# Guard values picked up later than they are sent, weights loaded one by one, release in two parts, and an early start on the last block's tiles

### What does this kernel compute?

```python
xn = (x - mu) / jnp.sqrt(var + LN_EPS) * gamma
q = xn @ Wq
k, v = jnp.split(xn @ Wkv, 2, axis=-1)
q = apply_rotary(q, cos, sin) * DHEAD ** (-0.5)
k = apply_rotary(k, cos, sin)
kt = jnp.einsum('bhnd,hde->bhne', k, W_bilinear)
sim = jnp.einsum('bhid,bhjd->bhij', q, kt)
attn = jax.nn.softmax(sim, axis=-1)
out = jnp.einsum('bhij,bhjd->bhid', attn, v)       # then @ Wo
x = _layernorm(x + out @ Wo)
x_prev = x shifted by one row
xr = mu_r * x + (1.0 - mu_r) * x_prev
xk = mu_k * x + (1.0 - mu_k) * x_prev
r = sigmoid(xr @ W_r.T)
k = square(relu(xk @ W_k.T))
x = _layernorm(x + r * (k @ W_v.T))
```

### What was edited?

- The job `ch` is split: `nd` (SyncE alone) sends the maxima to DRAM and fetches them back in all partitions, and `ch` (VectorE, GpSimd) takes them up some jobs later. In START the guard of quad g-2 is taken up inside quad g; the last two are taken up among the value jobs.
- The last guard is sent ahead of the loads of the feed-forward weights and taken up inside the first feed-forward block. Of these loads one is started at `ffn` and three more inside the `wo` jobs.
- The token shift is one subtraction on GpSimd (all four blocks) and two fused multiply-adds on VectorE; it was two products and two fused multiply-adds on VectorE, and in the last block one product each on ScalarE and GpSimd.
- `release` keeps the copies and the reciprocal; the eight small copies that spread it are in `spread`, two units later, and `scale` comes two units later too.
- The last feed-forward block starts its first four `wo` tiles on seven of eight chunks before the last attention output is scaled, and its first four `k` tiles go chunk by chunk together.
- Gaps and the start of the feed-forward blocks in the plan are shifted slightly, and a slot of the feed-forward counts 1/3.0 of a unit (was 1/2.95).

```diff
@@ -110,32 +110,42 @@
-                11: [("n", "q0", g)], 13: [("ch", g)]}
+                11: [("n", "q0", g)], 13: [("nd", g)]}
     def row_guard(nt):
-        return {3: [("sq", "q", 2 * nt)], 4: [("n", "q", 2 * nt), ("sq", "q", 2 * nt + 1)],
-                6: [("n", "q", 2 * nt + 1)], 8: [("ch", NQD + nt - 1)]}
-    start += quad(0)
-    for g in range(1, NQD):
-        start += weave(quad(g), guard(g - 1))
-    first += weave([("v", tt, 1) for tt in range(NTC)], guard(NQD - 1))
+        return {2: [("sq", "q", 2 * nt)], 4: [("n", "q", 2 * nt), ("sq", "q", 2 * nt + 1)],
+                6: [("n", "q", 2 * nt + 1)], 8: [("nd", NQD + nt - 1)]}
+    start += quad(0) + weave(quad(1), guard(0))
+    for g in range(2, NQD):
+        extra = guard(g - 1)
+        extra[10] = [("ch", g - 2)]
+        start += weave(quad(g), extra)
+    extra = guard(NQD - 1)
+    extra[4] = [("ch", NQD - 2)]
+    extra[16] = [("ch", NQD - 1)]
+    first += weave([("v", tt, 1) for tt in range(NTC)], extra)
     for nt in range(1, NNT):
         items = []
         for qd in range(NQD):
             it = ITEMS.index(("q", qd, nt))
             items += [("e", it), ("o", it)]
-        first += weave(items, row_guard(nt - 1) if nt > 1 else {})
+        extra = row_guard(nt - 1) if nt > 1 else {}
+        if nt > 2:
+            extra[7] = [("ch", NQD + nt - 3)]
+        first += weave(items, extra)
     first += [("gap", 3.0), ("sq", "q", 6), ("gap", 1.0), ("n", "q", 6), ("sq", "q", 7),
-              ("gap", 1.0), ("n", "q", 7), ("ffn",), ("gap", 2.0), ("ch", NQD + 2)]
+              ("gap", 1.0), ("n", "q", 7), ("ch", NQD + 1), ("nd", NQD + 2), ("ffn",)]
     def ffn(j, gaps):
         jobs = [("wo", j, h, tt) for h in range(2) for tt in range(4)]
-        jobs += [("gap", 3.0 * gaps), ("ln2", j), ("gap", 3.0 * gaps)]
+        jobs += [("gap", 3.0 * gaps), ("ln2", j), ("gap", 4.0 * gaps)]
+        if j == 0:
+            jobs.append(("ch", NQD + 2))
         jobs += [("t", j, ch) for ch in range(NCH)]
-        jobs += [("gap", 3.0 * gaps)]
+        jobs += [("gap", 2.0 * gaps)]
         jobs += [("k", j, dm) for dm in range(NCH)]
-        jobs += [("gap", 3.0 * gaps)]
+        jobs += [("gap", 2.0 * gaps)]
...
@@ -143,7 +153,7 @@
-        first += [("until", 128.0 * (j + 1) + 10.0)] + ffn(j, 1)
+        first += [("until", 128.0 * (j + 1) + 12.0)] + ffn(j, 1)
...
@@ -159,7 +169,7 @@
-    return 2.75 if job[0] in ("v", "e", "o", "n") else 2.95
+    return 2.75 if job[0] in ("v", "e", "o", "n") else 3.0
...
@@ -440,7 +448,7 @@
-                elif kind == "ch":
+                elif kind == "nd":
...
@@ -552,13 +560,15 @@
-                    for i in range(2, 6):
-                        load_wf(i)
+                    load_wf(2)
                 elif kind == "wo":
                     _, j, h, tt = job
                     if h == 1:
                         deviation(16 + 8 * j + tt)
-                    if tt == 3 and j > 0:
+                    if j == 0:
+                        if 4 * h + tt in (1, 4, 6):
+                            load_wf({1: 3, 4: 4, 6: 5}[4 * h + tt])
+                    elif tt == 3:
...
@@ -569,15 +579,18 @@
-                elif kind == "t" and job[1] == NNT - 1:
+                elif kind == "t":
                     _, j, ch = job
                     i = INDEX[job]
+                    yt = YTB[i % 2]
                     g.wait_ge(t_ev, i + 1)
-                    if ch >= 2:
+                    g.wait_ge(t_c0, i + 1)
+                    if i >= 2:
                         g.wait_ge(t_d, 2 * i - 2)
-                    g.tensor_scalar(out=TM2[ch % 2][1][:], in0=YTB[i % 2][:, 1:513],
-                                    scalar1=MURC[:, ch:ch + 1], op0=ALU.mult,
-                                    scalar2=None).then_inc(t_mp, 1)
+                    if ch < 2 and j > 0:
+                        g.wait_ge(k_sq, 8 * j)
+                    g.tensor_tensor(out=TMIX[i % 2][:], in0=yt[:, 1:513], in1=yt[:, 0:512],
+                                    op=ALU.subtract).then_inc(t_m1, 1)
...
@@ -604,7 +617,7 @@
-                if u % NTC == 4 and u >= NTC:
+                if u % NTC == 6 and u >= NTC:
...
@@ -652,9 +665,6 @@
-                    if job[1] == NNT - 1:
-                        s.mul(out=TM2[job[2] % 2][0][:], in_=bank(job),
-                              mul=MUKC[:, job[2]:job[2] + 1]).then_inc(t_ma, 1)
...
@@ -859,30 +863,16 @@
-                    if ch == 0 and 0 < j < NNT - 1:
-                        v.wait_ge(k_sq, 8 * j)
-                    for x, mu in enumerate((MUKC, MURC)):
-                        if j == NNT - 1:
-                            continue
-                        if i > 0:
-                            v.wait_ge(t_d, 2 * i - 1 + x)
-                        v.tensor_scalar_mul(out=TMIX[x][:], in0=yt[:, 1:513],
-                                            scalar1=mu[:, ch:ch + 1]).then_inc(t_m1, 1)
                     v.wait_ge(t_c0, i + 1)
                     v.tensor_copy(out=PRV[:, ch:ch + 1], in_=yt[:, 512:513]).then_inc(t_p0, 1)
                     if ch == 0 and j > 0:
                         v.wait_ge(k_mm, 8 * j)
                         v.wait_ge(r_mm, 8 * j)
-                    for x, (mu1, dst) in enumerate(((MUKC2, XK), (MURC2, XR))):
-                        if j < NNT - 1:
-                            v.wait_ge(t_m1, 2 * i + x + 1)
-                            mixed = TMIX[x]
-                        else:
-                            v.wait_ge(t_mp if x else t_ma, ch + 1)
-                            mixed = TM2[ch % 2][x]
+                    v.wait_ge(t_m1, i + 1)
+                    for mu, dst in ((MUKC, XK), (MURC, XR)):
                         v.scalar_tensor_tensor(
-                            out=dst[:, 512 * ch:512 * ch + 512], in0=yt[:, 0:512],
-                            scalar=mu1[:, ch:ch + 1], in1=mixed[:], op0=ALU.mult,
+                            out=dst[:, 512 * ch:512 * ch + 512], in0=TMIX[i % 2][:],
+                            scalar=mu[:, ch:ch + 1], in1=yt[:, 0:512], op0=ALU.mult,
...
@@ -924,6 +914,9 @@
+            def spread(blk):
...
@@ -943,7 +936,10 @@
+                if u % NTC == 2 and u > NTC:
+                    spread(u // NTC - 1)
             release(NBLK - 1)
+            spread(NBLK - 1)
...
@@ -1213,7 +1213,37 @@
+            last = NNT - 1
+            tiles = [("wo", last, 0, tt) for tt in range(4)]
+            t.wait_ge(f_ntt, NBLK - 1)
+            for job in tiles:
+                wait_read_of(job)
+                wf = weights_in(8 * last)
+                for ic in range(NCH - 1):
+                    output_matmul(job, wf, ic)
+            t.wait_ge(f_ntt, NBLK)
+            for job in tiles:
+                output_matmul(job, wf, NCH - 1).then_inc(o_mm, 1)
+            keys = [("k", last, dm) for dm in range(4)]
             for job in AFTER:
+                if job in tiles or job in keys[1:]:
+                    continue
+                if job == keys[0]:
+                    for k in keys:
+                        wait_read_of(k)
+                    wf = weights_in(8 * last + 2)
+                    for cc in range(NCH):
+                        t.wait_ge(t_d, 16 * last + 2 * cc + 1)
+                        for k in keys:
+                            ins = t.matmul(bank(k), wf[:, 512 * cc + 128 * k[2]:
+                                                       512 * cc + 128 * k[2] + 128],
+                                           XK[:, 512 * cc:512 * cc + 512],
+                                           start=(cc == 0), stop=(cc == NCH - 1))
+                            if cc == NCH - 1:
+                                ins.then_inc(k_mm, 1)
+                    continue
...
```

More of the change, by code:

```diff
@@ L170, in _advance, with _segment @@
     return now
+def _segment(now):
+    return int(now // NPV) * NPV
 GROUP = {}
@@ L177 @@
     _now = _advance(_now, _job)
-    GROUP[_job] = int(_now // NPV) * NPV
+    GROUP[_job] = _segment(_now)
     for _slots in STEPS.get(_job[0], ()):
-        GROUP[_job] = int(_now // NPV) * NPV
+        GROUP[_job] = _segment(_now)
         _now += _slots / _rate(_job)
 LATE = [job for job in DURING if GROUP[job] >= NU]
-AT_GROUP = {u: [] for u in range(0, NU, NPV)}
+AT_GROUP = {u: [] for u in range(0, NU, 2)}
 for _job in DURING:
@@ L274, in build_nc @@
     XRES = [A(f"XRES{i}", [128, 512], F32, offset=196672 + 2048 * i) for i in range(4)]
-    TM2 = [[A(f"TM2{i}{x}", [128, 512], F32, offset=131072 + 4096 * i + 2048 * x)
-            for x in range(2)] for i in range(2)]
     OST = A("OST", [128, 512], F32, offset=204864)
@@ L286, in build_nc @@
     MUKC = A("MUKC", [128, 8], F32, offset=211008)
-    MURC2 = A("MURC2", [128, 8], F32, offset=211040)
-    MUKC2 = A("MUKC2", [128, 8], F32, offset=211072)
     NRM = A("NRM", [128, 20], F32, offset=211104)
@@ L376, in build_nc @@
             sem("t_mm"), sem("t_ev"), sem("t_p0"), sem("t_c0"), sem("t_m1"), sem("t_d"))
```

(30 more changed lines are left out.)

### What does the profiler show before the change?

One profiled execution on the slowest core, in us unless ns is written; L12 is line 12 of the kernel. 1 busy time (PEld: TensorE's weight loads), 2 busy tenths in 40 slices (PEclk: granted clock), 3 DMA queues, 4 the chain that ended last, 5 costly groups with the idle time before them and its releaser, 6 DMA issues.

```text
span 1118.4 us, 20164 instructions; the slowest of 8 cores (1103.5 to 1118.4 us)
## 1 busy us (share of the span) xinstructions
PE 890.4 (80%) x6184; PEld 314.8 (28%) x6272; DVE 541.8 (48%) x1053; ACT 657.0 (59%) x705; POOL 270.7 (24%) x360
## 2 busy tenths in 40 slices
PE   4899875889896483297899978899989889995394
PEld 2543321222222120022223322333323223332242
DVE  4545353232445361156644457743555664355633
ACT  3532332577674373177778877878787777880402
POOL 6315342200232231101131123031131113022531
PEclk9788866999898696598999999899999899998697
DMA  8971100000030214610040465022445204138241
GB/s 233 282 137 28 31 2 12 11 1 3 12 71 23 50 30 80 121 57 21 1 75 7 91 152 128 6 39 39 77 110 137 57 2 76 26 82 188 45 76 76
DMA packets 24907, 75.33 MB, mean 67 GB/s; under 512 B 5352, under 2 KB 10856, under 8 KB 20072
## 3 DMA queue, kind: packets, MB, share of 16 engines
q0 software_dynamic: 9536, 48.50, 22.8%
q1 hardware_dynamic: 15272, 25.54, 7.2%
HBM read 101.55 MB, written 8.39 MB: 98 GB/s over the span
## 4 chain that ended last, share of the span: by engine, by line
PE 56%; DVE 13%; issue 10%; DMA 9%; ACT 5%; POOL 3%; SPq 3%; DVEq 1%; another core or an unknown queue 0%; ACTq 0%; POOLq 0%
PE psO L1177 9%; PE psL L1187 5%; PE psA L1154 5%; PE psF L1124 4%; PE psB L1154 4%; ACT PB L688 4%; DMA nscr<-NRM 3%; PE psG L1112 3%; SPq L440 3%; DVE BNS L718 2%; PE psB L1048 2%; PE psF L1080 2%; PE psG L1080 2%; PE psG L1048 2%; DMA NRB<-nscr 2%
## 5 line engine op out<-in xcount | busy, mean ns | idle before, releaser
L688 ACT ACTIVATE PB<-psA,CVEC 128x1024 bf16<-128x1024 f32 x256 | 286.2, 1118 | 236.2 <-PE psA L1154 232.4
L688 ACT ACTIVATE PB<-psB,CVEC 128x1024 bf16<-128x1024 f32 x256 | 284.6, 1112 | 0.0
L1177 PE MATMUL psO<-PB,VT 128*64 128x512 bf16 x1024 | 168.7, 410 | 53.6 <-DVE OST L923 52.9
L1154 PE MATMUL psB<-QT,KTT 64*128 64x512 bf16 x512 | 101.8, 392 | 20.4 <-ACT PB L688 20.3
L535 POOL TENSOR_TENSOR EO<-TROT,TROT 128x512 bf16<-128x512 f32 x64 | 80.0, 1272 | 156.8 <-DVE TROT L788 156.8
L592 POOL TENSOR_TENSOR QT<-OST,RSP 128x512 bf16<-128x512 f32 x32 | 43.2, 1351 | 268.5 <-DVE RSP L931 260.0
L1187 PE MATMUL psL<-PB,ONES 128*32 128x256 bf16 x2048 | 106.5, 286 | 0.0
L1154 PE MATMUL psA<-QT,KTT 64*128 64x512 bf16 x512 | 103.4, 400 | 3.9 <-ACT KTT L648 2.1
L1177 PEld LDWEIGHTS psO<-PB,VT 128*64 128x64 bf16 x1024 | 38.5, 110 | 154.8 <-issue 154.7
L931 DVE COPY RSP<-RCP 32x256 f32<-32x256 f32 x256 | 72.9, 285 | 10.3
L1187 PEld LDWEIGHTS psL<-PB,ONES 128*32 128x32 bf16 x2048 | 31.2, 95 | 112.3 <-issue 112.3
(11 more groups left out here) (259 smaller groups left out, 1210.4 us busy)
## 6 DMA issues: line engine op xcount, KB each, us to landing
XTL<-xres POOLq DMA_DIRECT2D x16, 512.0 KB, 15.0
WF<-wkf POOLq DMA_DIRECT2D x8, 1024.0 KB, 14.5
WF<-wr POOLq DMA_DIRECT2D x8, 1024.0 KB, 9.0
WF<-wvf POOLq DMA_DIRECT2D x8, 1024.0 KB, 8.7
XRES<-xres SPq DMA_DIRECT2D x32, 256.0 KB, 3.9
out<-Y SPq DMA_DIRECT2D x16, 512.0 KB, 2.8
WF<-wo POOLq DMA_DIRECT2D x6, 1024.0 KB, 12.1
TAB<-tab SPq DMA_DIRECT2D x4, 1024.0 KB, 20.1
```

The costliest lines, as they stand in the source:

```text
L688: s.activation(out=PB[u % (2 * NPV)][:], in_=SBANK[u % 2][:], func=AF.Exp, scale=f32(0.125), bias=CVEC[:, blk:blk + 1]).then_inc(f_exp, 1)
L1154: ins = t.matmul(SBANK[u % 2][:, 512 * hh:512 * hh + 512], KTT[64 * hh:64 * hh + 64, 2048 * pr + 128 * kc:2048 * pr + 128 * kc + 128], QT[ ...
L1177: t.matmul(PSO[64 * hh:64 * hh + 64, :], VT[:, lo:lo + 64], PB[u % (2 * NPV)][:, 512 * hh:512 * hh + 512], start=(kc == 0), stop=(kc == NT ...
```

### How long did it take before?

| what | value |
|---|---|
| time, median of 3 runs | 1123.52 us (1119.37 to 1191.34) |
| the profiled execution's own time | 1119.98 us |
| its span, slowest core (core 6) | 1118.4 us |
| spans of the 8 cores | 1103.5 to 1118.4 us |
| PE busy | 890.4 us (80%) |
| PEld busy | 314.8 us (28%) |
| ACT busy | 657.0 us (59%) |
| DVE busy | 541.8 us (48%) |
| POOL busy | 270.7 us (24%) |

### What did the forecast say?

The prediction took VectorE, standing in program order until the guard's maxima return from DRAM, as the bound. Its sum was 1120 - 77 + 8 - 5 - 4 = 1042 us, set to 1045 us, range 1028 to 1075 us.

### Did it help?

New time over old: 0.9316, so faster.

The changed kernel takes 1044.95 us (median of 4 runs, 1042.81 to 1056.62) where the kernel before took 1121.44 us (with a fourth run beside the three of the table above): a ratio of 0.9316, 95% interval 0.9281 to 0.9352. The prediction said 1045 us.

The account below looks back on a forecast made before the run.

Parts of the forecast that it names:

- an allowance of 3 us without a price: Whole kernel: removed waits may partly return as other waits of the same ordered queues; likeliest time 1045 us against 1042 summed.
- TensorE's two waits of 11.8 and 10.9 us: START: TensorE's waits for the rotated tile EO, behind VectorE standing for the guard, are removed, 22.7 us.
- 53.9 us of removed waits: First stretch of attention: TensorE's waits for the copy of psO, 40.7 us, and for squares, 13.2 us, are removed.
- 8 us given back: Estimated loss: fifth and sixth guards close behind their sends, squares asked for one job earlier, GpSimd's subtraction in a chain.
- 5 us returned by the clock: After each standstill the clock is low for some microseconds; without standstills perhaps 5 us come back, an estimate.
- The longest wait, 31.3 us: First stretch of attention: VectorE's longest of three standstills for the guard's maxima, 60.6 us together, on the path.
- the start of the tail held by transfers: Tail: 12.41 us of storing the previous block and 9.14 us of residual loads hold its start.
- the four key tiles: Tail: four key tiles going chunk by chunk save about three tiles' time, some 4 us.
- a chain with two hops: Token shift: GpSimd's subtraction enters such a chain, a cost counted within the 8 us given back.
- The early output tiles: Tail: starting the output tiles early is worth nothing or little, as transfers hold the start.
- The named way to the other side: Three feed-forward blocks during attention: subtraction and later spread and scale hold up queues, 25 us each, ending near 1125 us.

### Why the total was right and some of its terms were not

**The main cause.** The kernel went from 1121 to 1045 us chiefly because VectorE no longer stands still in program order until the guard's maxima are back from DRAM. With that edit alone on the kernel before (the maxima sent and taken up as two jobs, the last ones sent ahead of the weight loads) the kernel took 1055.13 us, a ratio of 0.942 against 0.932 for the whole change. All else without it gave 1091.64 us. VectorE had stood 40.5 us for this in START and 60.6 us between 320 and 480 us, and stands 0 us now.

**How close the total is, and how far that is luck.** The forecast's terms add up to 1042 us, and an allowance of 3 us without a price made it 1045; measured was 1044.95. By stages two misses nearly cancel: the tail was forecast 4 us shorter and grew by 3.5, the 24 later blocks of attention were forecast unchanged and gained 6.6. The mechanism carries the result; the agreement to a microsecond does not come from it.

**START.** The forecast took out TensorE's two waits of 11.8 and 10.9 us, 22.7 us. The first copy of psO comes 22.3 us sooner, and as much with the guards' edit alone. That is shown for the slowest core. One core that was granted a higher clock in the first 110 us (0.94 against 0.85) had taken 223.0 us for START before, not 235.5, and gained 9.8.

**From the first to the eighth copy of psO.** The forecast was 53.9 us of removed waits; with all of its 8 us given back and 5 us returned by the clock booked here, a net of 51 us. Measured were 51.3 us, 49.3 of them idle time of TensorE, but the terms are not those of the forecast. The guards' edit alone gave 44.4 us there. With the whole change but the copies of psO and psL, the spreading of the reciprocal and the scaling in the old order, this stretch took 190.6 us in place of 181.6: 9.0 us for which the forecast booked nothing. The give-back was real and of the kind that was named: of TensorE's 13.2 us of waits for squares 8.6 remain, and VectorE's wait for the rows that it squares rose from 2.4 to 20.4 us. The clock's 5 us are plausible and not isolated: the granted clock of the stretch rose from 0.84 to 0.92, and the mean matmul fell from 133.3 to 129.9 ns (157.75 us over 1183, 155.74 over 1199), by estimate 4 us over 1199 matmuls. In START the mean matmul did not get shorter (215.5 and 216.7 ns).

**The longest wait, 31.3 us.** The forecast read it as part of what the change removes, which is right, without saying why it was so long. The guard's 0.3 KB write took 26.69 us behind four residual tiles of its own queue and four weight tiles, 8.34 us with one weight tile and the four residual tiles, 1.56 us with neither ahead. Moving the last guard ahead of those loads, with nothing taken up later, gave a ratio of 0.975, about 28 us. Loading the weights one by one shortens the same wait, so nothing that it adds to the guards' edit can be seen: the separate gains of 44.4 us (guards) and 9.0 us (release) already come to 53.4 us in a stretch that gained 51.3. No run has the loads one by one as its only edit.

**The tail: the step that failed.** The forecast had the start of the tail held by transfers and unchanged, and the four key tiles saving some 4 us. The tail grew by 3.5 us, from 108.9 to 112.4 us. The key tiles' term itself was about right: from the last chunk of the token shift to the end it takes 53.0 us where it took 56.5. What the sum had at nothing are two costs ahead of that.
- The shift became a ring through GpSimd and VectorE of 2.82 us per chunk, and its eight chunks take 21.2 us where they took 17.6. With the old shift in the last block alone the tail took 106.1 us. The forecast had named "a chain with two hops", but in the 8 us given back, beside the guards.
- The first chunk starts 38.2 us after the last copy of psO, and started 34.8 us after it before. The early output tiles gain nothing there, as forecast: VectorE's first addition of the residual comes 12.66 us after that copy before and 12.32 us after it now, as it waits for the previous block's store in both. But a later residual tile is waited for 6.06 us, before 2.46. A weight load is now issued ahead of the residual loads; whether it delays them is open, and so is how much of the 3.4 us is spread between executions.

**The 24 later blocks** were not in the sum and gained 6.6 us. The release in two parts gave 4.6 us of it, and the new shift took 5.3 us: with the old shift in all blocks this stretch took 529.2 us, not 534.5. About 7 us are left (6.6 - 4.6 + 5.3) for the shifted gaps and starts of the plan and what remains; no run isolates them, so that is open.

**The named way to the other side** was that GpSimd's subtraction and the later spreading hold up ordered queues, some 25 us in each of three blocks, which was said to end near 1125 us (on the forecast's own sum of 1042 us, 75 us more make 1117). Half of its mechanism is real and a good deal smaller: the new shift costs 11 to 12 us in all (ratio 0.932 with it, 0.921 with the old shift back in all blocks; spans 1041.7 and 1029.5 us), 5.3 us during attention and 7.3 us in the tail. The later spreading is the contrary of a cost: with it back in the release, and the scaling two units earlier, the span is 12.0 us longer (ratio 0.945).

### What carries over to other kernels?

Where an engine takes its work in program order, a round trip to DRAM belongs in two jobs, send and take up, with other work between; and the send belongs ahead of any bulk load. (Whether the load's own queue or the other one matters more is not shown here.) When two edits shorten the same wait, their separate gains (65 and 29 us here) do not add, so put each alone on the kernel before and take each alone out of the kernel after. An operation moved to another engine to relieve a busy one pays only if the first does not have to wait for it: 0.97 us of VectorE's products less per chunk during attention became 1.1 us of waiting more on average. And a forecast whose total agrees is still to be checked stage by stage: here the tail missed by 7.5 us, and the later blocks hid it.

### What was not expected of the hardware?

A DRAM write of 0.3 KB took 17 times as long (26.69 us against 1.56 us) with 1 MB of its own queue and 4 MB of another queue ahead of it; with 1 MB and 1 MB it took 8.34 us. And in one execution of one program the eight cores need not be granted the same clock in the same stage: in the first 110 us core 4 had 0.94 and core 6 0.85, and their START took 223.0 and 235.5 us.
